# Attention passes joined with their node stages in a four-part graph network

## The edit

`attend_pass` and `fuse_phase` become `attend_layer`, under one barrier for each layer. A plan says at which step a chunk, all of whose edges are in, goes through its node stage (one kind of work a step) and at which step a tile of the next table is made; what is left over follows the last step. There are two tables, two `er` tables and two buffers of node features, used in turn. `acc` is cleared at each layer's start. To make room, the sums have two PSUM banks instead of four, the turned one-hots one instead of two, `z` is scaled in place, the flags and the table's row buffer are single, and the tile's copies are all on ScalarE. The steps are unrolled instead of looped. `el` and `er` come from TensorE with weights multiplied beforehand.

```diff
+def attend_plan(l):
+    chain_of = ["den", "loop", "fuse"] + ["gate"] * (l == 0) + ["out"] * (l == LAYERS - 1)
+    with_tiles, n_steps = l < LAYERS - 1, NG // RING
...
+    def drain(pending, tiles, order):
+        while pending or tiles:
+            if pending:
+                kind, q = pending.pop(0)
+                order += [("take", q)] * (kind == "den") + [(kind, q)]
+                if kind == chain_of[-1] and with_tiles:
+                    tiles += [("tile", t) for t in range(CS[q][0], CS[q][0] + CS[q][1])]
+            if tiles:
+                order.append(tiles.pop(0))
+        return order
...
+    for step in range(n_steps):
+        kind, q = pending[0] if pending else (None, None)
+        first = q is not None and -(-(ready_after(CS[q]) - 1) // RING) + 1
+        if kind is not None and (kind != "den" or step >= first):
+            pending.pop(0)
+            if kind == "den":
+                end[step - 1].append(("take", q))
+            mid[step].append((kind, q))
+            if kind == chain_of[-1] and with_tiles:
+                tiles += [("tile", t) for t in range(CS[q][0], CS[q][0] + CS[q][1])]
+        for _ in range(2 if step >= n_steps - 3 else 1):
+            if tiles:
+                end[step].append(tiles.pop(0))
...
 # TensorE, step
                     multiply(i, p, 0)
-                    if not last:
+                    for kind, q in now(mid, i, p):
+                        node(kind, q)
+                    if not final:
                         turn_hot(*after(i, p), 0)
...
                         look_up(*after(i, p))
+                    for kind, q in now(end, i, p):
+                        node(kind, q)
...
+                    if kind == "tile":
...
+                        for u in range(4):
+                            if i or u >= 2:
+                                pe.wait_ge(took, 5 * i + u - 1 if u >= 2 else 5 * i - u)
+                            nc.tensor.matmul(fb[:, u % 2, :], chunk(ht_next, (q, 1)), wrel[:, 4 * u:4 * u + 4, :].rearrange("p r o -> p (r o)"),
+                                             start=True, stop=True).then_inc(made, 1)
+                        pe.wait_ge(took, 5 * i + 3)
+                        nc.tensor.matmul(fb[:, 0, 0:D + 2 * H], chunk(ht_next, (q, 1)), wz[:, :], start=True, stop=True).then_inc(made, 1)
...
 # ScalarE, node
+                    elif kind == "tile":
...
+                        if i:
+                            act.wait_ge(stored_row, 16 * i)
+                        for u in range(4):
+                            act.wait_ge(made, 5 * i + u + 1)
+                            nc.scalar.copy(st[:, 4 * u:4 * u + 4, 0:D], fb[:, u % 2, :].rearrange("p (r o) -> p r o", o=D)).then_inc(took, 1)
+                        act.wait_ge(made, 5 * i + 5)
+                        nc.scalar.copy(st[:, :, D:ROW], fb[:, 0, 0:D + H].unsqueeze(1).to_broadcast([P, R16, D + H])).then_inc(rows_ready, 1)
...
+                        nc.scalar.copy(er_new[:, :], fb[:, 0, D + H:D + 2 * H]).then_inc(took, 1)
...
+                        act.dma_start(tab, st[0:full, :, :].rearrange("p r c -> p (r c)")).then_inc(stored_row, 16)
...
 # VectorE, end of step
                     scale(i, p, 3)
                     add(i, p, 0)
+                    nodes = now(mid, i, p) + now(end, i, p)
...
+                    for kind, q in nodes:
+                        node(kind, q)
...
+                    if kind == "tile":
+                        i = times.next(kind)
+                        dve.wait_ge(took, 5 * i + 5)
+                        if i:
+                            dve.wait_ge(stored_e, 16 * i)
+                        link(v.tensor_copy(er_parts[:, :, 0], er_new[:, :]))
...
+                        v.tensor_copy(er_parts[:, :, 2], er_rest[:, :]).then_inc(parted_er, 1)
...
-            attend_pass(nc, n, l, g_table, er_table, flag_table)
-            fuse_phase(nc, n, l, a["L3_gnn_W_rel"], g_table, er_table, out)
+            w_rel = a["L3_gnn_W_rel"][l + 1] if l + 1 < LAYERS else None
+            attend_layer(nc, n, l, g_table[l % 2], er_table[l % 2], g_table[(l + 1) % 2], er_table[(l + 1) % 2], flag_table, w_rel, ht_turns[l % 2], ht_turns[(l + 1) % 2], out)
```

More of the change, by code:

```diff
@@ L1374, in _, with all_kinds, attend_layer @@
                         sp.wait_ge(stored_row[1], 16 * (n_tiles // 2))
-                        sp.wait_ge(stored_e, 16 * (1 + n_tiles))
-def attend_pass(nc, n, l, table, er_table, flag_table):
+                        sp.wait_ge(stored_e, 16 * (2 + n_tiles))
+def attend_plan(l):
+    chain_of = ["den", "loop", "fuse"] + ["gate"] * (l == 0) + ["out"] * (l == LAYERS - 1)
+    with_tiles, n_steps = l < LAYERS - 1, NG // RING
+    def all_kinds():
+        return [(kind, q) for q in range(len(CS)) for kind in chain_of]
+    def drain(pending, tiles, order):
[8 more added lines that the diff above has]
+        return order
+    mid, end = [[] for _ in range(n_steps)], [[] for _ in range(n_steps)]
+    pending, tiles = all_kinds(), []
+    for step in range(n_steps):
[11 more added lines that the diff above has]
+                end[step].append(tiles.pop(0))
+    return mid, end, drain(pending, tiles, []), drain(all_kinds(), [], [])
+def attend_layer(nc, n, l, table, er_table, table_next, er_next, flag_table, w_rel, ht, ht_next, out):
     KC, KA = 12, 2
+    gating, last = l == 0, l == LAYERS - 1
+    mid, end, tail, redo = attend_plan(l)
+    n_steps = NG // RING
     with Phase(nc, f"att{l}") as ph:
@@ L1442, in before, with steps, now, rows_of @@
             return (i, 0) if p else (i - 1, 1)
[L1444 to L1450, removed]
-            finish(part.stop - 1, 1)
+        def steps(part, step, finish, drain):
+            for st in range(part.first * 2, part.stop * 2):
+                step(st // 2, st % 2, st == part.first * 2, st == part.stop * 2 - 1)
+            finish(part.stop - 1, 1)
+            for kind, q in redo if part.extra else tail:
+                drain(kind, q)
+        def now(table_of, i, p):
+            return table_of[2 * i + p] if 2 * i + p < n_steps else []
+        link_f, loaded, biased, turned_w = ph.sem("link_f"), ph.sem("loaded"), ph.sem("biased"), ph.sem("turned_w")
+        taken, den_made, den_read, gat_ready = ph.sem("taken"), ph.sem("den_made"), ph.sem("den_read"), ph.sem("gat")
+        rel_made, rel_ready, fused, hc_ready = ph.sem("rel_made"), ph.sem("rel"), ph.sem("fused"), ph.sem("hc")
+        gated, sig, h_ready = ph.sem("gated"), ph.sem("sig"), ph.sem("h_ready")
+        turned, x_new, stored = ph.sem("turned"), ph.sem("x_new"), ph.sem("stored")
+        made, took, rows_ready, stored_row = ph.sem("made"), ph.sem("took"), ph.sem("rows_ready"), ph.sem("stored_row")
+        parted_er, stored_e = ph.sem("parted_er"), ph.sem("stored_e")
+        chunk_done = h_ready if gating else hc_ready
+        d, rt, rel = (ph.sb(name, [P, 4 * P]) for name in ("d", "rt", "rel_v"))
+        gbias = ph.sb("gbias", [P, 1])
+        fb = ph.ps("fb", [P, 3, 4 * P])
+        if last:
+            o = ph.sb("o", [P, 4, D])
+        else:
+            wrel, st, wz = ph.sb("wrel", [P, R16, D]), ph.sb("st", [P, R16, ROW]), ph.sb("wz", [P, D + 2 * H])
+            er_new, er_rest = ph.sb("er_new", [P, H]), ph.sb("er_rest", [P, H])
+            er_parts = ph.sb("er_parts", [P, H, PARTS], BF16)
+        def rows_of(t):
+            full = min(P, N - t * P)
+            return table_next[t * P * R16:(t * P + full) * R16].rearrange("(p r) c -> p (r c)", r=R16), full
         with nc.Block() as block:
@@ L1467, in _, with load @@
             def _(sp):
+                times = Counts()
+                def load(st):
+                    sp.wait_ge(cut, st + 2)
+                    sp.dma_start(flags[:, :, :].rearrange("q a e -> q (a e)"), flag_table[st * RING * H:(st + 1) * RING * H, :]).then_inc(flags_in, 16)
+                    for s in range(RING):
+                        g0 = st * RING + s
+                        base = sp.value_load(n.base[0:1, g0:g0 + 1], min_val=0, max_val=NP - WIN)
+                        sp.wait_ge(er_done, g0 + 1)
+                        sp.dma_start(erw[:, g0 % (2 * RING), :], er_table[bass.ds(base, WIN), :]).then_inc(er_in[g0 % (2 * RING)], 16)
@@ new lines, in store @@
+                def store(kind, q):
+                    if kind == "tile":
+                        i = times.next(kind)
+                        sp.wait_ge(parted_er, i + 1)
+                        sp.dma_start(er_next[q * P:(q + 1) * P, :], er_parts[:, :, :].rearrange("p h k -> p (h k)")).then_inc(stored_e, 16)
+                    elif kind == "out":
+                        i, c = times.next(kind), CS[q]
+                        sp.wait_ge(x_new, i + 1)
+                        full = min(c[1], N // P - c[0])
+                        sp.dma_start(rows(out, (c[0], full)), o[:, 0:full, :]).then_inc(stored, 16)
+                        if full < c[1]:
```

(138 more changed lines are left out.)

307 lines of the change are left out of this document (55 added, 252 removed).

## What the kernel has to compute

```python
for l in range(3):
    ht = einsum('nd,rdo->nro', h, W_rel[l])          # 16 rows of every node: the table
    h_rel = segment_sum(ht[src, etype], dst) + h @ W_loop[l] + b_rel[l]
    z = (h @ W_gat[l]).reshape(n, 4, 32)
    el, er = sum(z * attn_l[l], -1), sum(z * attn_r[l], -1)
    e = leaky_relu(el[src] + er[dst], 0.2)
    ex = exp(e - segment_max(e, dst)[dst])
    alpha = ex / segment_sum(ex, dst)[dst]
    h_gat = segment_sum(alpha[:, :, None] * z[src], dst).reshape(n, 128) + b_gat[l]
    hc = concatenate([h_rel, h_gat], 1) @ W_fuse + b_fuse
    if l == 0:
        hc = hc * sigmoid(concatenate([hc, tw_mean], 1) @ W_gate + b_gate)
    h = relu(hc)
```

## Where the time went without the edit

| | |
|---|---|
| time, median of 3 runs | 4604.29 us (4601.12 to 4604.66) |
| the profiled execution's own time | 4605.45 us |
| its span | 4603.6 us |
| TensorE matmul busy | 2808.9 us (61%) |
| VectorE busy | 2486.5 us (54%) |
| ScalarE busy | 711.7 us (15%) |
| GpSimd busy | 2930.5 us (64%) |
| mean DMA rate | 97 GB/s |

### Its profile

The page is one execution under the profiler, slowest core; times in us unless marked ns, Lnnn a source line. Parts: engine busy times, 40 slices in busy tenths (PEclk is TensorE's granted clock), DMA queues, the critical chain, the costliest instruction groups (busy, mean ns, idle before and its releaser), DMA issues. The chain is left out here.

```text
span 4603.6 us, 56304 instructions
## 1 busy us (share of the span) xinstructions
PE 2808.9 (61%) x15581; PEld 2168.7 (47%) x15581; DVE 2486.5 (54%) x6116; ACT 711.7 (15%) x1247; POOL 2930.5 (64%) x2994
## 2 busy tenths in 40 slices
PE   0555545566566664565626776663776767376766
PEld 0555544444344453343416666431666643165655
DVE  2333344444455552333437676684676759476767
ACT  0000000000000100111222222111222211122221
POOL 0677757777677775777727777323777733477772
PEclk9777777777678886667758878786878889688788
DMA  2222212222122221234424444264444427444441
GB/s 66 61 55 58 55 45 55 55 55 57 48 58 57 58 62 36 84 117 137 164 93 107 107 107 107 82 278 169 106 106 107 106 79 308 158 107 107 106 107 50
DMA packets 211417, 446.69 MB, mean 97 GB/s; under 512 B 110081, under 2 KB 130097, under 8 KB 201851
## 3 DMA queue, kind: packets, MB, share of 16 engines
q0 software_dynamic: 113152, 261.74, 22.0%
q1 hardware_dynamic: 90346, 180.51, 10.4%
q10 hardware_dynamic: 7728, 2.26, 0.2%
HBM read 276.10 MB, written 168.19 MB: 97 GB/s over the span
## 5 line engine op out<-in xcount | busy, mean ns | idle before, releaser
L1463 POOL DMA_INDIRECT att_g<-g_table,c_i x1248 | 1235.6, 990 | 534.4 <-issue 379.3
L647 POOL DMA_INDIRECT conv_g<-h_table,c_src x832 | 788.2, 947 | 300.2 <-issue 240.4
L680 PE MATMUL conv_sums<-conv_oh,conv_g 128*128 128x256 f32 x1664 | 572.9, 505 | 403.0 <-DMA conv_g<-h_table,c_src 375.3
L1492 PE MATMUL att_ps<-att_oh,att_g 128*128 128x128 f32 x2496 | 653.0, 349 | 30.2 <-DVE att_exd L1663 21.0
L680 PEld LDWEIGHTS conv_sums<-conv_oh,conv_g 128*128 128x128 f32 x1664 | 398.0, 250 | 574.7 <-DMA conv_g<-h_table,c_src 477.7
L1493 PE MATMUL att_ps<-att_oh,att_zs 128*128 128x128 f32 x2496 | 562.4, 313 | 0.0
L647 POOL DMA_INDIRECT mean_g<-h_table,c_src x416 | 396.0, 952 | 173.7 <-issue 166.1
L1492 PEld LDWEIGHTS att_ps<-att_oh,att_g 128*128 128x128 f32 x2496 | 464.0, 231 | 80.2 <-issue 46.1
L647 POOL DMA_INDIRECT rel_g<-m_table,c_i x416 | 393.0, 945 | 164.7 <-issue 162.9
L1493 PEld LDWEIGHTS att_ps<-att_oh,att_zs 128*128 128x128 f32 x2496 | 460.6, 230 | 0.0
L682 PE MATMUL mean_sums<-mean_oh,mean_g 128*128 128x128 f32 x832 | 223.2, 361 | 218.7 <-DMA mean_g<-h_table,c_src 208.2
(11 more groups left out here) (303 smaller groups left out, 4560.2 us busy)
## 6 DMA issues: line engine op xcount, KB each, us to landing
g_table<-fuse_st SPq DMA_DIRECT2D x48, 2080.0 KB, 6.4
g_table<-rel_st SPq DMA_DIRECT2D x12, 2080.0 KB
g_table<-acc SPq DMA_DIRECT2D x12, 2080.0 KB, 8.0
att_g<-g_table,c_i POOLq DMA_INDIRECT x1248, 2.8
conv_g<-h_table,c_src POOLq DMA_INDIRECT x832, 2.5
mean_g<-h_table,c_src POOLq DMA_INDIRECT x416, 2.5
rel_g<-m_table,c_i POOLq DMA_INDIRECT x416, 2.4
att_flags<-flag_table SPq DMA_DIRECT2D x78, 64.0 KB
```

Source lines behind the costliest of these rows:

```text
L647: pool.indirect_dma_start(self.g[:, b, j, :], None, self.table, bass.IndirectOffsetOnAxis(ap=self.idx[:, t:t + 1], axis=0)).then_inc(part. ...
L680: ins = mm(self.ps[:, s, 0:2 * WIN], self.g[:, b, j, :], self.oh[:, k, j, :, :].rearrange("p a w -> p (a w)"), start=first, stop=last)
L1463: pool.indirect_dma_start(g[:, k, j, :], None, table, bass.IndirectOffsetOnAxis(ap=n.c_i16[:, t:t + 1], axis=0)).then_inc(part.got[k], 16)
L1492: nc.tensor.matmul(ps[:, s, 0:WIN], g[:, k, j, 0:D], oh[:, k, j, :], start=j == 0, stop=j == TPG - 1, skip_group_check=True)
```

## Forecast, written ahead of the run

GpSimd's gathers pace the steps, with little room on the chain for tiles; costs of 487 us against 510 removed make it 23 us faster, 4581 us. Range 4490 to 4690 eight times in ten; faster 0.53, same 0.08, slower 0.39.

## Timing with the edit

Run time went up by 2.4%.

The changed kernel takes 4706.82 us (median of 4 runs, 4702.07 to 4719.81) against 4602.7 us of the kernel before (4 runs, 4595.41 to 4604.66): a ratio of 1.0235, with a 95% interval of 1.0215 to 1.0255. The profiled execution has a span of 4706.5 us, against 4603.6.

What follows compares the result with a forecast made beforehand.

Steps and rivals of the forecast that it cites:

- the unfavourable case named: In the steps: TensorE, ScalarE and VectorE hand over one by one, a tile stalls each step 10 us, giving 4683 us.
- 7 us on each of 34 tiles: Layers 0 and 1, in steps: tile latency near 8 us, less 2.2 us room, plus a node step's matmul; 238 us.
- 10 us on slow steps of the last layer: Last layer's attention steps: an allowance of 10 us for slow steps, added to the costs.
- room for the tile: Between look-up and next transposes: about 2.2 us of TensorE's idle time, waiting for the last gather, subtracted from tile latency.
- the node stages' 465 us: Separate node stages of the three layers, 205, 202 and 58 us, counted as removed.
- 15 us of closing: Before each node stage: its pass's own closing, about 15 us a time, counted as removed, making 510 us in all.
- the remaining tiles at 12.7 us: Behind the last step: 16 tiles with one row buffer, copies about 5 us then a 7.5 us store; 203 us.
- the last chains: Behind the last layer's pass: two chunk chains remain, about 26 us; starts of chains in the other two layers, 10 us.
- the rivals: Follow-up explanations for long steps: the tile's load, or halved PSUM banks, unrolled steps and chunk work; no chances given.

## Looking back

### Why the prediction was wrong

The forecast was 23 us faster; the kernel became 104 us slower, 126 us from the forecast. The chain was named rightly, that a tile stands between the look-up of one step and the next step's transposes and that VectorE can't go on before ScalarE's last copy of it. But the measured time lay beyond even the unfavourable case named (4683 us, at 10 us for each tile in place of 7), although a tile cost less than that. Both sides of the sum were mis-sized: the steps cost 57 us more than predicted, and the ends (from the start of a layer's last step to the next layer's first step) gave back 69 us less.

**The cost in the steps: 248 us predicted, 305 measured. This is the main cause of the slowdown.** The prediction put 7 us on each of 34 tiles (238 us) and 10 us on slow steps of the last layer. The tiles cost 254.6 us in the steps, 8.0 us for each of the 32 that lie in them, where 7 would have been 224. Most of it is VectorE's wait: with VectorE's small conversion of `er` and its store moved one step later, and nothing else moved, the kernel took 4539.57 us, 167 us less than the change and 60 less than the kernel before. So the change loses by the place of five operations of 0.2 us, behind which VectorE's whole next step queues, for 9.75 us in one step of layer 1. What the other 87 us of the tiles consist of, TensorE's matmuls ahead of the transposes or the load of stores and copies, was not separated.

**Put at almost nothing: steps without a tile.** They became longer too: 21.4 us against 20.7, about 50 us in 75 steps (20.6, 14.5 and 14.9 us in a run with all tiles behind the pass), where the sum had 10. Before, the look-up ended 2.2 us ahead of VectorE's next step, which waited for the last gather; the prediction took that as room for the tile. These lines show one step's end of the kernel before, where the look-up ends at 3438.5 (start us, us, engine, line, operation, in brackets the idle time before and its releaser):

```profile
3436.36 0.55 DVE L1622 TENSOR_TENSOR acc<-acc,att_ps 128x384 f32 x1
3440.70 0.36 DVE L1637 TENSOR_REDUCE att_er<-att_ps_two 128x64 f32<-128x192 f32 x1 [3.78 <-DMA att_g<-g_table,c_i]
```

and a wait of TensorE ahead of the look-up in a step of the changed kernel:

```profile
3603.51 0.46 PE L1592 MATMUL att_ps<-att_oh,att_g 128*128 128x128 f32 x2 [0.59 <-DVE acc L1812]
```

From VectorE's end of the step to the look-up's end it was 1.6 us in this step before and 3.5 in that step of the change (the medians over all steps are 2.1 and 3.5), so most of the room was gone before the tile came. In the trace, TensorE's turned one-hots wait for the multiply of the second group, and that for VectorE's add (0.59 us). The change's halved PSUM banks stand there, and its single buffer of turned one-hots behind them, but neither was tried alone, nor the chunks' work: the cause of these 50 us stays open.

**What the ends give back: 271 us predicted, 202 measured.** The prediction took the node stages' 465 us and 15 us of closing in front of each, and charged the remaining tiles at 12.7 us and the last chains. The cadence was nearly right: 13.3 us a tile, of which 6.4 is waiting for the single row buffer's store. The 15 us of closing was wrong: in the kernel before, the last layer's last step begins at 4528.4 and its node stage at 4545, and VectorE is at work on a step for about 17 us (from 3420.0 to 3436.9 in the step shown above), so that time is the step itself and stays. In the last layer the end shrank by 26.3 us, where 47 was counted on. And the two tiles of layer 1's last step came in its end, where a tile costs about 13 us. Without the 45 us of closing, and with these two tiles among those behind the pass, the prediction's own sum gives back about 200 us; that is arithmetic on the rows and no run of its own.

**The single buffer.** With a second row buffer behind the last step the kernel took 4641.44 us, 65 us less than the change, with tiles 6.5 us apart in place of 13.3 where their chunk was ready. That alone leaves the kernel 0.9% slower than before; moving VectorE's wait makes it 1.35% faster. The two touch different stretches, but both together were not run.

**What the rivals were worth.** The gathers and the stores share the DMA engines at about 150 GB/s, but the gathers did not set the pace: VectorE waited for them 23 times in place of 73, and the faster variant, with the same bytes, moves up to 189 GB/s in a slice. Nor did moving the tile's matmuls further help: with them placed behind the next step's transposes too, the kernel took 4594.78 us; ScalarE's copies of the tile then stood directly ahead of its Exp, or of the load of Exp's table, in 31 steps.

The Trainium skill, page "Perfetto Trace Analysis", section "Optimization Strategy", says that interleaving stretches whose most-contended engines differ may help, and that a gap that keeps repeating can mean that there is too little on-chip memory for the next tile's buffer. The runs show both sides: interleaving as first made cost 2.35%, and gave 1.35% once the wait was moved. Behind the pass the repeating gap was indeed a missing buffer (65 us); in the steps it was not, but an instruction queued at a place where its input was still to come.

### What to carry to other kernels

When a second job is put between the steps of a pipeline, look for the engine that carries the pipeline from one step to the next, and let it never wait at the seam for the second job's result: give it that result one step later. What counts is the second job's whole latency through all engines, not its busy time (all 50 conversions took 9 us, and VectorE's waits ahead of the 32 in the steps 305). And the room on a chain before a change is no measure of the room after it, where the change takes buffers away.

### What the runs showed of the hardware that was not expected

With one row buffer behind the pass, the same matmuls took nearly twice as long in one half of a tile. Four passes of 128x512 took 1.95 us, and the next four 3.43 us, after TensorE had been idle 4.94 us for ScalarE's copy, which itself waited for the store; in the tile ahead of this one the two halves took 1.96 and 3.78 us:

```profile
3113.78 1.96 PE L1664 MATMUL att_fb<-att_wrel,ht_second 128*128 128x512 f32 x4 [1.35 <-ACT att_er_new L1770]
3120.68 3.78 PE L1664 MATMUL att_fb<-att_wrel,ht_second 128*128 128x512 f32 x4 [4.95 <-ACT att_st L1765]
...
3127.11 1.95 PE L1664 MATMUL att_fb<-att_wrel,ht_second 128*128 128x512 f32 x4 [0.49 <-ACT att_er_new L1770]
3134.01 3.43 PE L1664 MATMUL att_fb<-att_wrel,ht_second 128*128 128x512 f32 x4 [4.94 <-ACT att_st L1765]
```

Windows of the changed kernel around the last two (busy us and count of each engine, granted clock, DMA share, GB/s), and of the whole stretch:

```profile
3127.00:3134.00 7.00, 1.95 (x4) 0.68 (x4) 0.85 (x5) 1.10 (x3) 0.00 (x0) 0.97 0.73 305
3134.00:3138.00 4.00, 3.99 (x8) 1.88 (x8) 0.00 (x0) 1.55 (x4) 0.00 (x0) 0.63 0.01 2
...
3092.00:3213.00 121.00, 68.27 (x110) 27.33 (x110) 18.79 (x64) 40.12 (x59) 0.00 (x0) 0.71 0.34 142
```

and the corresponding stretch with two buffers:

```profile
3090.00:3175.00 85.00, 53.12 (x127) 22.36 (x126) 20.05 (x67) 40.88 (x59) 0.00 (x0) 0.86 0.49 202
```

The granted clock averages 0.71 with one buffer, against 0.86 with two and in the first node stage of the kernel before. In the four us behind the wait it was 0.63: the clock had fallen to its lower level of 1.2 GHz for a part of the next matmuls. A wait for a store thus cost twice, once as the wait and once in the matmuls behind it. The Trainium skill, page "TensorE: Matmul & The Clock Gate", section "What's actually happening", says that the low clock is the resting state and that activity lifts it; these windows agree (0.97 from the matmuls ahead of the wait to its end, 0.63 behind it).
